# State products of the linear-attention block in 32-column tiles, with the state update moved to GpSimd

## What was changed

The state product is made in tiles of two heads by two heads: 32 columns of weights, 32 columns moving, four tiles side by side down the partitions for each half, so that the result has 64 columns in place of 256. VectorE copies these 64 columns out of PSUM, into the place of K by tokens. GpSimd then multiplies them with the head mask, which spreads them over the 256 columns of the block diagonal (`E1`, `E2`), and adds them to the state (`S1`, `S2`). The scratch for that lies in the slot of V, so that the first layer's V waits for `S2`; the scratch of the normalization after `cproj` moves to another buffer. Every engine's list of turns is a new one.

```diff
             def outer(u, k_tok):
                 for t in range(LT):
-                    ins = mm(psum[u][:, BANK + t * P:BANK + (t + 1) * P], k_tok[u][:, t * P:(t + 1) * P],
-                             values[u][:, t * LPT // 2:(t + 1) * LPT // 2, :, :], start=True, stop=True)
+                    for j in range(LPT // 2):
+                        ins = mm(psum[u][j * PAIR:(j + 1) * PAIR, BANK + t * PAIR:BANK + (t + 1) * PAIR],
+                                 k_tok[u][:, t * P + j * PAIR:t * P + (j + 1) * PAIR],
+                                 values[u][:, t * LPT // 2 + j, :, :], start=True, stop=True)
...
-            def grow_state(u, state, n):          # VectorE
-                ds = psum[u][:, BANK:BANK + D].rearrange("p (t h e) -> p t h e", t=LT, h=LPT)
-                v.tensor_tensor(tmp[u].rearrange("p (t h e) -> p t h e", t=LT, h=LPT), ds,
-                                head1[:, None, :, None].to_broadcast([P, LT, LPT, LD]),
-                                ALU.mult).then_inc(*I(u, f"dS{n}"))
-                dve.wait_ge(dve_done[u], at(dve_done, u, f"dS{n}"))
-                st = state[u][:, :, :].rearrange("p t n -> p (t n)")
-                v.tensor_tensor(st, st, tmp[u], ALU.add).then_inc(*I(u, f"S{n}"))
+            def own_heads(u, n):                  # VectorE
+                ds = psum[u][:, BANK:BANK + LT * PAIR]
+                v.tensor_copy(dS[n - 1][u], ds).then_inc(*I(u, f"dS{n}"))
...
+            def grow_state(u, state, n):          # GpSimd
+                pool.wait_ge(dve_done[u], at(dve_done, u, f"dS{n}"))
+                if n == 2:
+                    pool.wait_ge(pool_done[u], at(pool_done, u, "S1"))
+                spread = KTf[u].rearrange("p (t c a e) -> p t c a e", t=LT, c=LPT // 2, a=2)
+                for t in range(LT):
+                    ins = g.tensor_tensor(
+                        spread[:, t], dS[n - 1][u].rearrange("p (t a e) -> p t a e", t=LT, a=2)[
+                            :, t, None, :, :].to_broadcast([P, LPT // 2, 2, LD]),
+                        head1[:, :].rearrange("p (c a) -> p c a", a=2)[:, :, :, None].to_broadcast(
+                            [P, LPT // 2, 2, LD]), ALU.mult)
+                ins.then_inc(*I(u, f"E{n}"))
+                pool.wait_ge(pool_done[u], at(pool_done, u, f"E{n}"))
+                st = state[u][:, :, :].rearrange("p t n -> p (t n)")
+                g.tensor_tensor(st, st, KTf[u], ALU.add).then_inc(*I(u, f"S{n}"))
...
                 elif s == "o1":                   # GpSimd: after bd2 and O1_keep
+                    grow_state(u, S1, 1)
+                    yield
+                elif s == "o2":
+                    grow_state(u, S2, 2)
                     yield
...
                 elif s == "v":                    # ScalarE: the V of layer 0
+                    else:
+                        act.wait_ge(pool_done[u], at(pool_done, u, "S2"))
```

More of the change, by code:

```diff
@@ L56 @@
              "rdot", "rsum", "gsum", "e1", "sig", "G", "R", "A1a", "A1b",
[2 rows of a table removed]
+             "Lmin", "Lclip", "Gc", "rGc", "u", "O1", "dS1", "En",
+             "A2a", "A2b", "O", "dS2", "lnc_stats", "lnc_agg", "lnc_eps", "lnc", "mid_x",
              "lnz_stats", "lnz_agg", "lnz_eps", "z",
@@ L63 @@
              "lnf_stats", "lnf_agg", "lnf_eps", "lnf", "out"]
-POOL_STEPS = ["XT_halo", "ln0_rstd", "gdot", "XT_keep", "O1_halo", "gcb", "Vu", "acc", "bd2", "O1_keep",
+POOL_STEPS = ["XT_halo", "ln0_rstd", "gdot", "XT_keep", "O1_halo", "gcb", "Vu", "acc", "bd2", "O1_keep", "E1", "S1", "E2", "S2",
               "lnc_rstd", "lnz_rstd",
@@ L77 @@
 PERIOD = {
[L78 to L88, removed]
+    "sp": "CBDDDAAADACCCCBBBBDDDDDAAAAACCCBBBBCCADAB",
+    "pool": "DCABACADDCDDCDACBAAABBCDDCDDBAADACBAACCBDCACACBCBBBDBBABBDBCBADDCDACCAABDCBCDBBAADDBABDCDDAA"
+          "BCBDCAAACC",
+    "act": "BACBDAACAACCDACCCACDAACCACBBBBBDBDBDAABACDBCCBABDDDDDACADAAACCACDCCCBBABDDCBADBABBDBBABDCDBC"
+          "CDDDCDDCDACABABCBDDAAACBCAAABDCBCACDADBCCDBDBBBDBADDBABACDCCDBDA",
+    "pe": "BDBDABAACDCABCDCACBDDADCADCAACCAADACCBDCABBACDABDDCBACAABCDBCDCBBADBABDDBACBDDCAABCABDDACCDA"
+          "CBACBBDCADDCBDDBACABDADABBDBCBDBACCCBDBCDADCDCADCCBDDAABCBDBCADABDBABCBAADBAACDDCCADDADCBABC"
+          "CDBCDBABDBBAABBDCABCCACACBDC",
+    "dve": "CCDACCCDCBDAAAAACCCBCACDDACDCADABCACDCBAABCABBDDCBCADCADBDBDAABABBACABADCCDBCDCCDCDBABAABDAD"
+          "ACBBCCDBCDAACBDAABCCDDBBACBCBDAABBDCCCDADBBABBBADCABBDCCBCDBBBBADDDDDBACDCDDDACBBBDDCCDCCCAA"
+          "AAACBCDABDABDAADCCAABABBDDCBBADDCCDDDABDBCABBACBDBBDCCDBABADBCBADCADADAA",
 }
 BEGIN = {
[5 rows of a table removed]
[5 rows of a table added]
 }
@@ L171, in build @@
         Ktok, K2tok = own_slot(K3, 0), own_slot(K3, 1)
-        xin, dots, tmp, xo = K2tok, K2tok, KTf, K2Tf
+        xin, dots, xo = K2tok, K2tok, K2Tf
+        dS = [[b[:, i * LT * PAIR:(i + 1) * LT * PAIR] for b in Ktok] for i in range(2)]
         QT, QmT = ([b[:, i * KD * (P + 1):(i + 1) * KD * (P + 1)].rearrange("p (t n) -> p t n", t=LT) for b in qT]
@@ L180, in build @@
         sc = big
-        gdot = gcb = OT = hn
+        gdot = gcb = OT = tmp = hn
         xs = [b.rearrange("p t n -> p (t n)")[:, 0:P] for b in hT]
@@ L1054, in stage @@
                     yield
-                    grow_state(u, S1, 1)
+                    own_heads(u, 1)
                     yield
@@ L1076, in stage @@
                     yield
-                    grow_state(u, S2, 2)
+                    own_heads(u, 2)
                     yield
@@ L1082, in stage @@
                     yield
-                    ln_apply(u, tmp[u], S[:, BANK:BANK + D], "lnc", "lnc")
+                    ln_apply(u, tmp[u][:, :], S[:, BANK:BANK + D], "lnc", "lnc")
                     dve.wait_ge(dve_done[u], at(dve_done, u, "lnc"))
                     dve.wait_ge(x1_in[u], prog.chunk[u] * 16 + 16)
-                    v.tensor_tensor(x1[u][:, :], tmp[u], x1[u][:, :], ALU.add).then_inc(*I(u, "mid_x"))
+                    v.tensor_tensor(x1[u][:, :], tmp[u][:, :], x1[u][:, :], ALU.add).then_inc(*I(u, "mid_x"))
                     yield
```

## What the kernel has to compute

```python
W = K[..., :, None] * V[..., None, :]           # per head: 16 x 16 outer product of each token
Wc = jnp.cumsum(W * R / Gc, axis=1) * Gc
O1 = jnp.einsum('blhd,blhde->blhe', Q, Wc)
E = V[:, 1:] - O1[:, :-1]
W2 = jnp.cumsum(K2[..., :, None] * E[..., None, :], axis=1)
O2 = jnp.einsum('blhd,blhde->blhe', Qm, W2)
out = (O1 + O2) @ c_proj_w.T
```

## Baseline

| | |
|---|---|
| time, median of 3 runs | 2076.86 us (2074.66 to 2077.59) |
| profiled execution, its own time | 2074.95 us |
| its span in the profile | 2073.2 us |
| TensorE matmul busy | 1951.6 us (94%), 14464 instructions |
| TensorE weight load busy | 1432.1 us (69%) |
| VectorE busy | 1599.4 us (77%), 4864 instructions |
| ScalarE busy | 1004.6 us (48%) |
| GpSimd busy | 627.1 us (30%), 896 instructions |
| granted TensorE clock, mean | 0.984 of full speed |

### Its profile

The page is one execution under the profiler, slowest core; times in us unless marked ns, Lnnn a source line. Parts: engine busy times, 40 slices in busy tenths (PEclk is TensorE's granted clock), DMA queues, the critical chain, the costliest instruction groups (busy, mean ns, idle before and its releaser), DMA issues.

```text
span 2073.2 us, 44250 instructions
## 1 busy us (share of the span) xinstructions
PE 1951.6 (94%) x14464; PEld 1432.1 (69%) x14464; DVE 1599.4 (77%) x4864; ACT 1004.6 (48%) x2519; POOL 627.1 (30%) x896
## 2 busy tenths in 40 slices
PE   6999999999999999999999999999999999999996
PEld 4576765787667876577765777667776678766785
DVE  6976699577995679957799567996689866898664
ACT  2346344564355533555436454355543555535543
POOL 3432233222332223322233222432123322243220
PEclk9999999999999999999999999999999999999998
DMA  6010110010000100001000011000110001100010
GB/s 216 1 35 24 36 33 6 30 45 26 23 13 24 46 30 20 13 24 48 28 19 13 24 49 34 13 22 15 50 34 12 23 14 52 32 12 24 12 47 22
DMA packets 58756, 64.52 MB, mean 31 GB/s; under 512 B 15996, under 2 KB 41104, under 8 KB 58512
## 3 DMA queue, kind: packets, MB, share of 16 engines
q1 hardware_dynamic: 53904, 57.24, 8.4%
q10 hardware_dynamic: 4608, 4.20, 0.6%
HBM read 19.43 MB, written 4.19 MB: 11 GB/s over the span
## 4 chain that ended last, share of the span: by engine, by line
PE 43%; issue 26%; DVE 12%; POOL 8%; DMA 2%; SPq 1%; ACT 1%; POOLq 0%; DVEq 0%; ACTq 0%
PE psum L911 6%; PE psum L822 6%; PE psum L925 6%; PE psum L845 5%; PE psum L889 3%; PE psum L880 3%; PE psum L812 3%; PE psum L863 2%; DMA row<-X 2%; POOL zz L506 2%; PE psum L829 2%; POOL qT L511 1%; POOL rstd L414 1%; DVE big L964 1%; PE psum L917 1%
## 5 line engine op out<-in xcount | busy, mean ns | idle before, releaser
L414 POOL TENSOR_TENSOR rstd<-ve,mhalf 128x1 f32<-128x1 f32 x192 | 117.3, 611 | 695.6 <-DVE ve L956 375.9
L911 PE MATMUL psum<-hT,w 128*128 128x128 f32 x2560 | 324.8, 278 | 2.1 <-ACT hT L537 1.8
L911 PEld LDWEIGHTS psum<-hT,w 128*128 128x128 f32 x2560 | 304.4, 192 | 26.0 <-issue 20.9
L537 ACT ACTIVATE big<-big,gr 128x256 f32<-128x256 f32 (+1 forms) x512 | 294.1, 577 | 56.3 <-DVE gr L1144 56.0
L506 POOL TENSOR_TENSOR zz<-zz,mhalf 128x16 f32<-128x16 f32 x64 | 186.3, 2911 | 177.3 <-DVE zz L1098 177.3
L822 PE MATMUL psum<-wqkv,hT 128*128 128x512 f32 x512 | 232.5, 597 | 0.0
L1138 DVE CUSTOM_DVE_ANT_0 big<-psum,band 128x256 f32<-128x256 f32 (+1 forms) x512 | 187.1, 402 | 14.0 <-issue 13.3
L925 PE MATMUL psum<-w,big 128*128 128x256 f32 (+1 forms) x768 | 190.9, 391 | 0.8 <-DVE big L1197 0.8
L537 ACT ACTIVATE hT<-psum 128x256 f32<-128x256 f32 x128 | 49.2, 384 | 291.0 <-PE psum L803 127.3
L537 ACT ACTIVATE big<-psum 128x512 f32<-128x512 f32 (+2 forms) x192 | 136.0, 717 | 111.3 <-PE psum L822 108.6
L537 ACT ACTIVATE big<-psum,b1g 128x128 f32<-128x128 f32 (+1 forms) x384 | 111.8, 368 | 146.5 <-PE psum L911 93.8
(11 more groups left out here) (140 smaller groups left out, 3683.4 us busy)
## 6 DMA issues: line engine op xcount, KB each, us to landing
K<-K SPq DMA_DIRECT2D x64, 256.0 KB, 2.4
V<-V SPq DMA_DIRECT2D x64, 256.0 KB, 2.5
K<-x SPq DMA_DIRECT2D x32, 128.0 KB, 2.1
x<-x SPq DMA_DIRECT2D x32, 128.0 KB, 2.4
out<-V ACTq DMA_DIRECT2D x32, 128.0 KB, 1.7
hT<-X SPq DMA_DIRECT2D x64, 56.0 KB, 1.9
wqkv<-wqkv SPq DMA_DIRECT2D x2, 1536.0 KB
w<-w SPq DMA_DIRECT2D x2, 1364.0 KB
```

The costliest lines, as they stand in the source:

```text
L414: g.tensor_tensor(rstd[u][:, :], ve[u][:, :], mhalf[:, 0:1], ALU.pow).then_inc(*I(u, name))
L537: return nc.scalar.activation(out_, in_, func, **kw)
L911: ins = mm(S[:, c + n * P:c + (n + 1) * P], w1_s[l][:, k, o + j * P:o + (j + 1) * P], hT[u][:, k, 1:P + 1], start=k == 0, stop=k == KD - 1)
```

## Timing with the edit

About level: a run takes 0.41% less time than it did.

The changed kernel takes 2066.28 us (median of 5 runs, 2063.48 to 2071.04), the kernel before beside it 2076.76 us: a ratio of 0.9959, 95% interval 0.9940 to 0.9978. That is 10.5 us less. The profiled executions took 2071.04 us after and 2074.95 us before, so these two executions differ by only some 4 us.

The account below looks back on a forecast made before the run. The prediction took TensorE to bound the kernel where the change acts. From 2076.9 us it took 7 for the tiles and 9 for less waiting on VectorE, and added 4 for GpSimd: about 2065 us, range 2046 to 2083 us.

Parts of the forecast that it names:

- The small tiles save TensorE 4 to 12 us, taken as 7: State product on TensorE: sixteen small records replace four wide ones, saving 0.06 to 0.2 us for each of 64 products.
- The move takes 45 us off VectorE, and TensorE waits 8 to 10 us less: VectorE's masked copy becomes a smaller plain copy and its state addition leaves: 0.7 us for each of 64 products.
- GpSimd takes 90 us more, mostly in idle time, charged at 4 us: GpSimd gains two spreads and one addition, about 1.4 us each time; 4 us charged for holding up other sequences' work.
- The broadcast that was feared for: GpSimd's broadcast, for which TensorE already waits 17.0 us; GpSimd's added work could hold it up, within the 4 us charge.
- The new turn order is neutral, but for GpSimd's part of it: All engines' turn lists: no term of its own in the sum; named only with GpSimd's state updates in the slower case.
- The strongest way to a slower kernel: GpSimd's state updates delay reciprocal roots and broadcasts; TensorE's waits grow some 20 us, about 2090 us; chance of slower 0.18.

## Looking back

### Why the prediction came out where it did

The main cause of the measured gain is the new code, tiles and move together: in the old turn order it takes 27.3 us off (2076.13 to 2048.86 us). The new turn order, made in the same change, gives 17.4 us back; beside its own runs of the kernel before, the change as made is 10.5 us faster. The forecast of 2065 us lies by the measured 2066.28 us, but that closeness is luck: the gain of the new code is more than double the net 12 us that were forecast, and the order, of which only GpSimd's part was charged, takes the surplus back.

- *The small tiles save TensorE 4 to 12 us, taken as 7.* Mis-sized. It was worked out at 34 ns a record, the rate of records of 128 columns by their durations, against 0.60 us for the wide product, of which the row that it names shows 0.55 us. With 32 columns the sixteen records take 0.24 us, 15 ns each, and the work ahead of them also ends 0.11 us sooner. With the tiles alone, in the old order, TensorE's busy time fell by 26.8 us. Yet the time fell by only 7.7 us, as 18.8 us came back as idle time, mostly behind VectorE. The forecast had the net effect of the tiles alone, but not for its reason, and not what they are worth once VectorE is relieved.
- *The move takes 45 us off VectorE, and TensorE waits 8 to 10 us less.* With the addition alone moved to GpSimd, in the old order, the kernel took 2067.16 us, 9.0 us less. So the size holds, and so does the claim that VectorE matters although TensorE is the bound; the way there isn't shown, as TensorE was idle for 122.1 us in that trace, against 121.6 us before. With the tiles in place the move does shorten its waiting, from 140.4 to 127.8 us of idle time. What the forecast missed is that the two parts help each other: with both in the old order, TensorE is busy 31.8 us less and idle only 6.2 us more, and the gain is 27.3 us where the two single ones add up to 16.7.
- *GpSimd takes 90 us more, mostly in idle time, charged at 4 us.* It took 101.1 us more. No net charge showed. TensorE's waits for GpSimd add up to 20.0 us before, 13.6 us in the changed kernel and 10.8 us with the new code in the old order. The broadcast that was feared for, 17.0 us before, is no longer waited for in the changed kernel; but that comes from the new order, as it is gone with the old code in the new order too; in the old order it is 7.5 us with the tiles alone and 17.5 us with the addition alone moved. In its place TensorE waits 11.8 us for another broadcast of GpSimd (2.0 us before), and 11.5 us with the old code in the new order.
- *The new turn order is neutral, but for GpSimd's part of it.* This step failed most. The same new code takes 2048.86 us in the old order and 2066.28 us in the new one; the old code in the new order takes 2111.65 us, 35.5 us more than in its own. TensorE's waits for GpSimd explain little of it: they are 2.8 us longer in the new order than in the old one with the same new code. In the new list VectorE makes one sequence's last masks behind other sequences' work, TensorE stands still for 3.7 us in each period, and the clock falls from the higher level (2.4 GHz) toward the lower (1.2 GHz): 0.79 in the mean over the 8 us that hold the end of the stall and the work behind it. Putting those masks two turns ahead, with nothing else changed, gave 2051.53 us and so won 14.8 of the 17.4 us; TensorE's busy time made up 14.3 of the 18.9 us between the two traces. (By the ratios to the kernel before, run beside each, it is 0.70 of the 0.90 per cent that the order costs.) The rest of the order's cost was not taken apart.

The strongest way to a slower kernel, as it was told, was GpSimd holding up the others. The true way was one engine further: VectorE, and through it TensorE's clock.

The Trainium skill (TensorEngine Tiling (Array Packing), Key Properties) says that a change of the tiling mode drains TensorE. The trace of before fits: the weight loads of the wide product, right behind the 32-column tiles, waited 0.20 us with nothing else to release them, 64 times, 13.5 us in all, and the new product in the same tiling shows no such wait ahead of it. But the tiling still changes behind the new product, and the weight loads there wait only about 0.05 us, from 68.70 to 68.75 us. So the size of that wait does not come from the change of tiling alone. These are the weight loads before and after:

```profile
1045.99 0.81 PEld L690 LDWEIGHTS psum<-big,VE 128*32 128x32 f32 x32
1047.01 0.52 PEld L698 LDWEIGHTS psum<-VE,K 128*128 128x128 f32 x4 [0.20 <-issue]
```

```profile
68.40 0.30 PEld L723 LDWEIGHTS psum<-VE,K 128*32 128x32 f32 x16
68.75 0.30 PEld L700 LDWEIGHTS psum<-big,V 64*128 64x128 f32 x4
```

No run here separates the drain from the shorter product.

### What to carry to other kernels

Two changes that each relieve one of two tightly coupled engines should be tried together: alone, one may show only part of what it saves, because the rest turns into a wait for the other engine, as 18.8 of the 26.8 us did with the tiles alone here. A turn order belongs to the code that it was made for; time new code in the old order too, or the order's cost is taken for the code's. And look for TensorE's longest single stalls and not only for the sum of its waits: in this kernel the slow matmuls behind such a stall cost more than the stall.

### What the runs showed of the hardware

Column tiles with little to move are cheaper than the forecast took them: sixteen records of 32 moving columns take 0.24 us until the next work starts, 15 ns each, about half of the 28 ns of the records with 128 columns ahead of them (0.90 us for 32).

VectorE and GpSimd slow each other in some of the places where they meet. VectorE's rotary addition (L1137), whose inputs both lie in SBUF, took 1.81 us (median 1.225) in 8 of its 64 executions, once a period, while GpSimd multiplied beside it (L482), and this lengthened the stall told of above. Not every meeting costs VectorE time: 23 of the 64 ran wholly beside other work of GpSimd in about the usual time. GpSimd's small addition, 0.221 us in the median, took 1.27 us when it started beside another of these additions. Timeline of VectorE and of GpSimd in after:

```profile
1107.31 1.22 DVE L1137 TENSOR_TENSOR big<-big 128x1024 f32<-128x1024 f32 x1
```

```profile
1107.33 1.27 POOL L476 TENSOR_TENSOR acc<-acc,logG 128x16 f32<-128x16 f32 x1
```

That fits what the Trainium skill (GPSIMD Engine Reference, Specifications) states, that GpSimd shares its SBUF interfaces with VectorE and the two contend when VectorE has two inputs in SBUF. VectorE's busy time fell by 27.1 us where its instructions for the products take about 45 us less (58.7 us before, 13.8 us for 64 copies of 215 ns); three groups with two inputs in SBUF grew by 12.3 us of the missing 18 (79.4 to 82.9, 44.3 to 49.6 and 45.0 to 48.5 us). The second comes with the order: it takes 49.6 us with the old code in the new order, and 44.3 us with the new code in the old one. The first comes with the new code (81.9 us in the old order, and 78.7 us for the old code in the new one). The third is long with either (48.3 and 50.1 us).
